# Source-sorted edge slots padded to 128 a tile, every column summed by itself, and half of the row scaling on ScalarE

**Trace summary.** The page is one execution under the profiler, slowest core; times in us unless marked ns, Lnnn a source line. Parts: engine busy times, 40 slices in busy tenths (PEclk is TensorE's granted clock), DMA queues, the critical chain, the costliest instruction groups (busy, mean ns, idle before and its releaser), DMA issues. The chain is left out here.

```text
span 7450.2 us, 108212 instructions
## 1 busy us (share of the span) xinstructions
PE 5217.2 (70%) x22262; PEld 3987.1 (54%) x22263; DVE 3936.1 (53%) x14853; ACT 2374.8 (32%) x7938; POOL 3649.7 (49%) x3691
## 2 busy tenths in 40 slices
PE   0101888399788835993888688718689997777698
PEld 0101666266466624772666466616256664666576
DVE  6801666533366551113888688771355544888622
ACT  0100222322222211221777477701411142444321
POOL 3576777577177707703777377600067701444200
PEclk9955777599777757996888788859789995555599
DMA  4104333100033424552334333400045510000000
GB/s 184 41 29 34 96 97 95 25 10 9 28 100 99 97 56 146 177 176 74 102 96 96 69 99 96 83 9 12 17 121 130 128 21 6 6 6 6 17 11 17
DMA packets 408085, 506.93 MB, mean 68 GB/s; under 512 B 219984, under 2 KB 314379, under 8 KB 406764
## 3 DMA queue, kind: packets, MB, share of 16 engines
q0 software_dynamic: 153856, 320.64, 18.5%
q1 hardware_dynamic: 245420, 169.04, 8.2%
q10 hardware_dynamic: 8640, 15.65, 0.6%
HBM read 432.25 MB, written 72.79 MB: 68 GB/s over the span
## 5 line engine op out<-in xcount | busy, mean ns | idle before, releaser
L694 POOL DMA_INDIRECT e_ROWS<-table,e_IDX x2080 | 2097.9, 1009 | 1154.5 <-ACT e_IDX L711 567.4
L779 PE MATMUL e_psO<-e_ROWS,e_S 128*128 128x257 f32 (+3 forms) x4160 | 1401.1, 468 | 89.9 <-DVE e_ROWS L867 85.3
L779 PEld LDWEIGHTS e_psO<-e_ROWS,e_S 128*128 128x128 f32 x4160 | 902.4, 250 | 189.3 <-issue 73.5
L811 PE MATMUL e_psS<-ident,e_S 128*128 128x128 f32 x2080 | 531.6, 347 | 561.0 <-DVE e_S L958 536.0
L717 ACT ACTIVATE e_ST<-e_psS 128x256 f32<-128x256 f32 x1040 | 396.8, 381 | 1245.8 <-PE e_psS L811 1243.5
L2197 POOL DMA_INDIRECT e_ROWS<-table,e_IDX x440 | 422.2, 959 | 635.4 <-ACT e_IDX L2214 515.0
L811 PEld LDWEIGHTS e_psS<-ident,e_S 128*128 128x128 f32 x2080 | 314.8, 176 | 740.5 <-DVE e_S L958 583.4
L750 ACT ACTIVATE e_VAL<-e_S,e_FAR 128x128 f32<-128x128 f32 x1520 | 507.9, 392 | 343.4 <-DVE e_FAR L943 339.1
L795 PEld LDWEIGHTS e_psZ<-e_NB,e_ST 128*128 128x128 f32 x2400 | 416.5, 246 | 265.3 <-issue 231.3
L1463 PE MATMUL m_psA<-XT,m_W 128*128 x1440 | 409.3, 442 | 193.6 <-DMA m_W<-in_fw 132.3
L795 PE MATMUL e_psZ<-e_NB,e_ST 128*128 128x2 f32 (+1 forms) x2400 | 439.1, 289 | 136.3 <-DVE e_NB L925 74.6
(11 more groups left out here) (412 smaller groups left out, 9664.6 us busy)
## 6 DMA issues: line engine op xcount, KB each, us to landing
m_W<-in_mW SPq DMA_DIRECT2D x64, 1024.0 KB, 5.6
e_ROWS<-table,e_IDX POOLq DMA_INDIRECT x2520
src_table<-os_fill ACTq DMA_DIRECT2D x20, 726.0 KB
e_FE<-src_table SPq DMA_DIRECT2D x220, 64.0 KB
src_rec<-in_attr SPq DMA_DIRECT2D x3, 3234.0 KB
rows<-pt_zeros SPq DMA_DIRECT2D x4, 2048.0 KB, 13.1
m_XR<-rows SPq DMA_DIRECT2D x32, 256.0 KB
results<-m_Y SPq DMA_DIRECT2D x32, 256.0 KB, 2.2
```

What stands on the lines that cost most here:

```text
L694: pool.indirect_dma_start(out=ROWS[:, v, i, :], out_offset=None, in_=table, in_offset=bass.IndirectOffsetOnAxis(ap=IDX[:, v, i:i + 1], axi ...
L779: ins = pe.matmul(psO[:, v % 2, 0:tw], S[:, v, i, :], ROWS[:, v, i, :], start=(i == 0), stop=(i == G - 1))
L811: ins = pe.transpose(psS[:, v % 2, i * P:(i + 1) * P], S[:, v, i, :], k.ident[:])
```

**Old kernel.**

- time, median of 3 runs: 7451.06 us (7423.99 to 7457.87)
- profiled execution: time / span: 7452.09 / 7450.2 us
- mean granted TensorE clock: 0.782
- PE busy: 5217.2 us, 70%
- DVE busy: 3936.1 us, 53%
- ACT busy: 2374.8 us, 32%
- POOL busy: 3649.7 us, 49%

**Computes.**

```python
# graph attention (4 heads of 64; later 2 heads of 128)
h = x @ Wh
s = (h @ a1)[src] + (h @ a2)[dst]
e = exp(-leaky_relu(s, 0.2))
rowsum = segment_sum(e, src)
hp = segment_sum(e[:, None] * h[dst], src) / rowsum[:, None]
# filter: acc[i] += (attr[e] @ G.T) * xj[j], by src
```

**Patch.** By source, each tile now gets whole columns of 128 slots: 420 columns, 210 pairs. A pair may hold two tiles, so each column has its own tile number, its own result in PSUM and its own addition to the accumulator, one after the other. In the attention passes by source VectorE scales column 0 and ScalarE column 1, one instruction a head. The tile number of each column is found with a transpose, a comparison over 25 partitions and a product with ones. The scatters are spread anew over the stages and have no stage of their own; the slots are read back in three pieces inside the first pass.

```diff
-def groups_of(edges):
-    most = (edges + NT * (SLOTS - 1)) // SLOTS
-    return -(-most // U) * U
+def columns_of(edges, size):
+    most = (edges + NT * (size - 1)) // size * (size // P)
+    return -(-most // (U * G)) * (U * G)
...
 place_edges, VectorE:
-            then(dve.tensor_tensor(past[:], g_f[:].unsqueeze(2).broadcast_to([1, n_groups, NT]),
-                                   end_g[0:1, :].unsqueeze(1).broadcast_to([1, n_groups, NT]), ALU.is_ge))
-            then(dve.tensor_reduce(tile_r[:], past[:], AX.X, ALU.add))
-            then(dve.tensor_scalar(tile_of, tile_r[:], float(NT - 1), None, ALU.min))
+            dve.wait_ge(end_out, 1 + 1)
+            then(dve.tensor_copy(end_c[:], psum[0:NT, 2, 0:1]))
+            dve.tensor_scalar(past[:], g_f[:], end_c[:], None, ALU.is_ge).then_inc(past_made, 1)
+            dve.wait_ge(past_sum, 1 + 1)
+            then(dve.tensor_scalar(tile_of, psum[0:1, 1, 0:n_groups], float(NT - 1), None, ALU.min))
 place_edges, TensorE:
+            pe.wait_ge(ended, 1 + 1)
+            pe.transpose(psum[0:NT, 2, 0:P], end_g[:], k.ident[:]).then_inc(end_out, 1)
+            pe.wait_ge(past_made, 1 + 1)
+            pe.matmul(psum[0:1, 1, 0:n_groups], k.ones[0:NT, 0:1], past[:], start=True, stop=True).then_inc(past_sum, 1)
...
 edge_pass, SyncE (first pass only):
+            pieces = [slice(0, U * G), slice(U * G, 4 * U * G), slice(4 * U * G, other.shape[1])]
+                for p, piece in enumerate(pieces):
+                    sp.dma_start(meta[:, piece, :], by_part[:, piece, 0:2]).then_inc(meta_in[p], 16)
 edge_pass, ScalarE, called first in body(it, j) as ahead(scale_half, it, j + 1):
+            def scale_half(it, j):
+                g, v = it * U + j, j % U
+                act.wait_ge(q["guarded" if guard else "weighed"], 1 + g + 1)
+                for h in range(na):
+                    part = slice(h * f1, h * f1 + hd)
+                    ins = act.activation(ROWS[:, v, 1, part], ROWS[:, v, 1, part], ACT.Copy,
+                                         scale=ROWS[:, v, 1, h * f1 + hd:(h + 1) * f1])
+                ins.then_inc(q["half_scaled"], 1)
 (ScalarE and VectorE wait for pieces 1 and 2 between the ten-group prologue and the loop)
 edge_pass, TensorE:
+                if shared:
+                    pe.wait_ge(q["half_scaled"], 1 + g + 1)
-                need(pe, q["kept"], it, j - 1)
+                need(pe, q["kept"], it, j - 1, each)
                 for i in range(G):
-                    ins = pe.matmul(psO[:, v % 2, 0:tw], S[:, v, i, :], ROWS[:, v, i, :],
-                                    start=(i == 0), stop=(i == G - 1))
+                    ins = pe.matmul(psO[:, v % 2, i % each, 0:tw], S[:, v, i, :], ROWS[:, v, i, :],
+                                    start=(shared or i == 0), stop=(shared or i == G - 1))
 (rate: the near term by tiles[i]; U * G tile numbers loaded a loop instead of U, also on VectorE)
 edge_pass, VectorE:
+            def keep_columns(it, j, tiles):
+                g, v = it * U + j, j % U
+                dve.wait_ge(q["summed"], 1 + g + 1)
+                for i in range(G):
+                    a = acc[:, ds(tiles[i], 1), :].squeeze(1)
+                    dve.wait_ge(q["kept"], 1 + g * G + i)
+                    dve.tensor_tensor(a, psO[:, v % 2, i, 0:tw], a, ALU.add).then_inc(q["kept"], 1)
-                r = ROWS[:, v, :, :].rearrange("p i (h f) -> p (i h) f", f=f1)
+                here = 1 if shared else G
+                r = ROWS[:, v, 0:here, :].rearrange("p i (h f) -> p (i h) f", f=f1)
 (edge_filter: the same two results in PSUM and two additions)
...
 program:
-                cuts = [12, 72, 124, 168, m]
+                cuts = [10, 86, 153, m]
-                            edges, own=cuts[0])
+                            edges, size=P, own=cuts[0])
-                scatter_edges(nc, "os_rest", part(3))
-            read_slots(nc, "os_read", src_table, *S[0:2])
-            edge_pass(nc, k, "e0", table0, *S, near[:], acc[:], guard=True)
+            edge_pass(nc, k, "e0", table0, *S, near[:], acc[:], guard=True, slots=src_table)
```

More of the change, by code:

```diff
@@ L89, in stage, with need @@
     nc.clear_and_free_semaphores(st.sems)
-def need(eng, sem, it, back):
+def need(eng, sem, it, back, per=1):
     if isinstance(it, int):
         if it * U + back > 0:
-            eng.wait_ge(sem, 1 + it * U + back)
+            eng.wait_ge(sem, 1 + (it * U + back) * per)
     else:
-        eng.wait_ge(sem, 1 + it * U + max(back, 0))
+        eng.wait_ge(sem, 1 + it * (U * per) + max(back, 0) * per)
 def only_groups(n_groups):
@@ L183, in run, with place_edges @@
                 pool.wait_ge(self.scattered[b], 16 * sent[b])
[L186 to L198, removed]
+def place_edges(nc, k, tag, seg, oth, attr, table, row, rec, tile_of, edges, size=SLOTS, jobs=(), own=0):
     pb, m = seg.shape
@@ L227, in place_edges @@
         start = st.sb("start", [P, NT])
[L228 to L231, removed]
+        g_i = st.sb("g_i", [NT, n_groups], I32)
+        g_f = st.sb("g_f", [NT, n_groups])
+        past = st.sb("past", [NT, n_groups])
+        end_c = st.sb("end_c", [NT, 1])
         fill = st.sb("fill", [P, fill_cols, rw], I32)
-        psum = st.ps("psum", [P, 2, 512])
+        psum = st.ps("psum", [P, 3, 512])
         loaded = st.sem("loaded")
@@ L239, in place_edges @@
         summed = st.sem("summed")
+        ended, end_out, past_made, past_sum = (st.sem(n) for n in ("ended", "end_out", "past_made", "past_sum"))
         hits = st.sem("hits")
@@ L311, in _ @@
             dve.wait_ge(summed, 1 + 2)
-            then(dve.tensor_scalar(tot_i[:], psum[:, 1, 0:NT], float(SLOTS - 1), None, ALU.add))
-            then(dve.tensor_scalar(tot_j[:], tot_i[:], SLOTS.bit_length() - 1, None, ALU.arith_shift_right))
+            then(dve.tensor_scalar(tot_i[:], psum[:, 1, 0:NT], float(size - 1), None, ALU.add))
+            then(dve.tensor_scalar(tot_j[:], tot_i[:], size.bit_length() - 1, None, ALU.arith_shift_right))
             then(dve.tensor_copy(n_grp[:], tot_j[:]))
-            then(dve.tensor_tensor_scan(end_g[:], ones_t[:], n_grp[:], 0.0, ALU.mult, ALU.add))
+            dve.tensor_tensor_scan(end_g[:], ones_t[:], n_grp[:], 0.0, ALU.mult, ALU.add).then_inc(ended, 1)
+            dve.wait_ge(ended, 1 + 1)
             then(dve.tensor_tensor(start[:], end_g[:], n_grp[:], ALU.subtract))
-            then(dve.tensor_scalar(start[:], start[:], float(SLOTS), -1.0, ALU.mult, ALU.add))
+            then(dve.tensor_scalar(start[:], start[:], float(size), -1.0, ALU.mult, ALU.add))
             then(dve.tensor_tensor(start[0:pb, :], psum[0:pb, 0, 0:NT], start[0:pb, :], ALU.add))
@@ L635, in _, with edge_pass @@
             act.wait_ge(finished, 1 + NT)
-def edge_pass(nc, k, tag, table, other, local, tile_of, near, acc, softmax=None, guard=False):
+def edge_pass(nc, k, tag, table, other, local, tile_of, near, acc, softmax=None, guard=False, slots=None):
     na = near.shape[2]
@@ L645, in edge_pass @@
     hd = f1 - 1
-    n_loop = tile_of.shape[1] // U - 1
+    n_loop = other.shape[1] // (U * G)
     ahead = only_groups(n_loop * U)
     nr = na if softmax is None else 2 * na
+    shared = softmax is None
+    each = G if shared else 1
     with stage(nc, tag) as st:
@@ L657, in edge_pass @@
         psZ = st.ps("psZ", [P, 2, 512])
-        psO = st.ps("psO", [P, 2, 512])
+        psO = st.ps("psO", [P, 2, each, 512])
         q = {s: st.sem(s) for s in ("idx_made", "sel", "sel_t", "sel_out", "rated", "added", "leaky", "weighed",
-                                    "guarded", "scaled", "summed", "kept")}
+                                    "guarded", "scaled", "half_scaled", "summed", "kept")}
         gathered = [[st.gather_sem(f"gathered{u}_{i}") for i in range(G)] for u in range(U)]
         cleared = st.sem("cleared")
+        if slots is not None:
+            pieces = [slice(0, U * G), slice(U * G, 4 * U * G), slice(4 * U * G, other.shape[1])]
+            meta = st.sb("meta", [P, other.shape[1], 2], I32)
+            meta_in = [st.sem(f"meta_in{p}") for p in range(len(pieces))]
+            noted = st.sem("noted")
         if softmax is not None:
@@ L684, in zeta, with _ @@
             return psZ[:, v % 2, 0:G * nr].rearrange("p (i a) -> p i a", a=nr)
+        if slots is not None:
+            @block.sync
+            def _(sp):
+                by_part = slots.rearrange("(p c) w -> p c w", p=P)
+                for p, piece in enumerate(pieces):
+                    sp.dma_start(meta[:, piece, :], by_part[:, piece, 0:2]).then_inc(meta_in[p], 16)
         @block.gpsimd
@@ L755, in body @@
                     ahead(scale_rows, it, j + 1)
+                if shared:
+                    ahead(scale_half, it, j + 1)
                 ahead(turn, it, j + 5)
@@ L762, in body @@
                 ahead(index, it, j + U)
+            if slots is not None:
+                act.wait_ge(noted, 1 + 2)
             for j in range(-U, 0):
```

(95 more changed lines are left out.)

2 lines of the change are left out of this document (1 added, 1 removed).

**Estimate beforehand.** GpSimd was taken to set the pace in the passes by source and, with holes, in the set-up. 7451 - 80 (pairs) - 70 (set-up) - 20 (cheaper pairs) = about 7281 us; predicted 7280, 8 times in 10 between 7215 and 7350.

**Effect.** Run time went down by 2.5%.

The changed kernel takes 7253.82 us (median of 4 runs, 7243.76 to 7268.6) against 7446.06 us before (the median with a fourth run added to the three above): a ratio of 0.9747, 95% interval 0.9715 to 0.9779. That is 192 us less; the two profiled executions differ by 208 us.

What follows compares the result with a forecast made beforehand.

Steps and rivals of the forecast that it cites:

- The pairs: Passes e0, e2, e6: ten pairs fewer in each remove about 27 + 27 + 26 = 80 us.
- The holes of the set-up: Set-up's placing stages: shorter tile numbering and 31 more scatters fill most of GpSimd's idle; one boundary goes: about 38 us.
- The hidden read-back: Before e0's first gather: read-back of slots hides behind first twenty gathers; of 41.7 us 10 remain, 32 us gained.
- The price of a pair: Inside pairs by source: shorter gathers, partly offset by tile-number loads and waiting for ScalarE's half; net 20 us gained.
- halving VectorE's scaling: Inside a pair: if the long scaling stretches e0's gathers (1069 ns against scatters' 960), returns up to 0.1 us a pair.
- the loads of twice as many tile numbers: TensorE and VectorE, passes by source: with waiting for ScalarE's half, take back some of the pair gain; no own size.
- The rival: All three passes: TensorE or VectorE becomes the limit, 3.05 us a pair, 7551 us; slower by over 0.5% given 0.03.

Runs made afterwards that it cites:

- e2: Not a run: a pass by source of the kernel; 610.3 us before the change, 559.6 us after.
- e6: Not a run: a pass by source of the kernel; 567.8 us before the change, 531.9 us after.
- e0: Not a run: a pass by source, following the set-up; from first gather to its end 634.0 us before the change, 629.4 us after.
- e7: Not a run: the router pass of the kernel, no instruction changed; 671.0 us before the change, 621.5 us after.

**Why the prediction was right in its sum, and where its steps were not.**

The forecast was 7280 us, from three terms: 80 us for ten pairs fewer in each of three passes, 70 us in the set-up, 20 us for cheaper pairs. 7253.82 us was measured, inside the range of 7215 to 7350. The main cause of the outcome is the smaller number of columns: with 440 columns instead of 420 in the changed kernel the time rises from 0.9747 to 0.9865 of the kernel before, 88 us of the 192 (give or take 28). The other terms were not what they were said to be, and that the sum came out is in part luck: a gain of 49.5 us that nobody forecast stands in for about 45 us that did not come.

- **The pairs, forecast 80 us, measured 88 by the time of the whole and 113 by the three passes of the profiled executions.** The price was taken as that of an average pair, 2.6 to 2.7 us. The removed columns are empty ones, and they cost more: all their slots read one row of the table, and with 440 columns the last twenty pairs took 32 to 35.5 us a ten in e2 and e6, where ten pairs take about 25 in e6. With different rows in the empty slots those of e6 fell to 24 to 25.
- **The holes of the set-up, forecast 38 us, measured 33.** More scatters in the placing stages and one stage less brought the last scatter from 664.95 to 632.15 us. The size was right, though the two holes that were to be filled fell only from 41.1 to 20.5 us together.
- **The hidden read-back, forecast 32 us, measured less than 10.** The forecast said that of a gap of 41.7 us before the first gather 10 would remain. They did (10.64 us), but the first gather was the wrong mark: the loop of e0 starts only when the last piece of the slots is there, at 680 us, and GpSimd idles 12.1 us on it. With the read-back put into its own stage again the first gather came 30 us later, the first addition 7 us and the end of e0 9 us later, and the whole took 0.9750 instead of 0.9747. The forecast's sentence that the read-back "hides behind the first twenty gathers" is a step that failed: twenty gathers last 30 us, but the pass then needs the rest of the slots and had not yet begun to sum.
- **The price of a pair, forecast 20 us gained, measured nothing.** With 440 columns, as many as before, the three passes took 1765 us from first to last addition, and 1763 to 1771 us in the four profiled executions with their code of before. That halving VectorE's scaling shortens the gathers was right: 1069 ns before, 968 after, 1051 with both columns on VectorE again. This agrees with the Trainium skill, GPSIMD Engine Reference, section Specifications, which names contention with VectorE instructions that have two inputs in SBUF. Undoing the ScalarE half alone made e2 31 us longer and e0 16 us shorter, 8 us in all, within the intervals; in e0 the granted clock rose with it from 0.80 to 0.87, so how much of the 16 us is the wait for ScalarE's four instructions a pair (1.06 us) is not shown. And the loads of twice as many tile numbers were named in the forecast and given no size of their own: they stop TensorE for 3.5 to 4.4 us in every round of ten pairs. With ten numbers loaded on TensorE, e0 is 44 us shorter and the whole 55 us faster (give or take 31); e2 gains 1.5 us, as GpSimd sets its pace and hides the gap.
- **Why e0 gained only 4.6 us from ten pairs fewer.** Two things ate the gain: the 44 us of tile numbers, and 23.1 us more between its first gather and its first addition (17.4 us before, 40.5 after), which is the read-back moved into the pass. From the first addition on, e0 is 27.7 us shorter.
- **The router pass e7, not forecast, 49.5 us.** Its instructions are those of before. In the kernel before, 75 packets of 8 kB went over the instruction queue during the pass, and VectorE stood 4.1 to 6.5 us at all but the last of 15 loop tops; after the change it was 5 packets and 1.5 to 3.7 us. The 15 stops add up to 77.0 us before and 37.3 after, 40 of the 49.5 us. 147 harmless VectorE instructions ahead of the pass in the kernel before, which put the loop where the change puts it, took e7 from 671.0 to 622.2 us and the whole to 0.9925. So a quarter of the gain is the place of a loop in its program, and an accident of the change. It made up for what the read-back and the cheaper pairs did not bring.
- **The rival**, a pair at 3.05 us in all three passes, did not come. In e0 a pair costs 3.01 us for a few pairs after a loop top, while the granted clock is 0.50, and 1.9 to 2.5 us later in the round, 2.80 us on average; e2 runs at 2.58 us and e6 at 2.53.
- **The clock in two stretches.** Of the 36 us that e6 gained, 13 lie in its first ten pairs, and they go with the granted clock there: 42.2 us at 0.57 before, 28.8 at 0.84 after. It varies from execution to execution with either kind of passes. In three other profiled executions in which these passes had their code of before, the same ten pairs took 33.9 us at 0.72, 29.1 at 0.85 and 27.6 at 0.90, and with the changed passes they took 43.3 at 0.54 and 25.2 at 0.97. The 15 us between e0 and e2, where nothing changed, go with the clock too: 674 to 681 us in every execution with the changed passes, at 0.87; 687 to 692 us in three with the passes of before, at 0.84 to 0.86, but 677 us in the fourth, at 0.87. That the change itself brought these 28 us is not shown.

Stops of VectorE at loop tops of the router pass, before (first) and after, as the timeline shows them:

```profile
6373.74 0.19 DVE L867 TENSOR_TENSOR e_ROWS<-e_ROWS 128x32 f32<-128x32 f32 x1 [6.04 <-issue]
...
6415.68 0.19 DVE L867 TENSOR_TENSOR e_ROWS<-e_ROWS 128x32 f32<-128x32 f32 x1 [4.17 <-issue]
```

```profile
6210.95 0.19 DVE L901 TENSOR_TENSOR e_ROWS<-e_ROWS 128x32 f32<-128x32 f32 x1 [3.65 <-issue]
...
6249.62 0.19 DVE L901 TENSOR_TENSOR e_ROWS<-e_ROWS 128x32 f32<-128x32 f32 x1 [1.50 <-issue]
```

What stays open: why TensorE is granted its full clock 10 us into e6 in one execution and 36 us into it in another, whether the change has a part in the clock between e0 and e2, and how the 16 us of e0 divide between ScalarE's instructions and the clock. No run separates them.

**What to carry to other kernels.**

When a transfer is hidden, ask what the loop needs before its first round, not when the first instruction can start; the first sum is the mark. Count what happens once in a loop round (register loads, fetched instructions) beside what happens per tile: ten tile numbers more, 2.3 us in a round of 28, cost e0 more than its ten removed pairs gave back. Give padding slots different rows to read, or leave the padding out. And when a stretch that nobody touched gets faster or slower, compare the granted clock and the packets of the instruction queue over it before believing a story, and move the code with real instructions to test it.

**What the runs showed of the hardware.**

- A loop of 281 VectorE instructions cost 49 us more or less over its pass by its place alone: 75 against 5 packets of instructions. By the Trainium skill, Runtime: NRT & Kernel Launch, section Instruction fetch mechanics, an engine other than TensorE holds two blocks of 256 instructions, and a taken branch out of them waits for a fetch; a loop of 281 can touch three such blocks or two. That the loop is fetched again in each round agrees with the packets, five a round, and with the run with 147 instructions; a packet here is 8 kB, where that section gives refills of 16 KiB, and where the blocks' borders lie no run here shows.
- Twenty tile numbers loaded by TensorE take 4739 ns and stop it for up to 4.4 us; ten take 2402 ns, with a longest gap of 2.1 us: 240 ns a number. The same section of the Trainium skill gives about 200 ns a register, for loads whose source it puts in HBM. By it 4 us for twenty is an estimate; the load measured here, of numbers in SBUF, is a fifth longer.
- Indirect gathers in which all 128 slots read the same row take 0.54 us a packet against 0.15, and keep the DMA engines 87.9% busy in e6's last columns, where they are 34.0% busy with different rows.
- A gather of GpSimd takes 1050 to 1070 ns in e0 beside a VectorE operation of 512 elements on two SBUF inputs and 968 beside one of 256. In e6, where the operation of 512 elements reads one of its inputs from PSUM, it takes 959 ns.
- TensorE can be granted half its clock in a pass in which it is always busy: 0.50 (1.2 GHz) for the first 36 us of e6 in one execution, 1.00 after 10 us in another. Ten pairs cost 42.2 us in the first case and 28.8 in the second.
